# A two-layer graph network on one core: the work between the layers and ahead of the last stage put in another order

## The diff under test

The last full group's list of steps goes at two steps a batch instead of one. Six groups of hidden matmuls instead of eight stand ahead of the last turns, the rounds' counts follow pairs of the other ten, and of the first chunk's five output tiles only two are computed ahead of the second loop, in the order of tiles 4 and 3; the others, and the normalization of tiles 0 to 3, go into its first batches. The next chunk's hidden groups move to batches 3 to 7. Ahead of the last stage the mean over the nodes is formed as one row (256 columns a matmul, with one column as weights) and turned; ScalarE shares the normalization; three chunks instead of one are transposed ahead of the experts, into a buffer for each; the first output tile of a chunk waits for each hidden block instead of for all. The diff, cut to its core:

```diff
+EARLY = 6
+AHEAD = 3
...
-            if c:
-                return PS[:, 6 + u % 2, 0:D]
-            return PS[:, (6, 7, 4, 5, 5)[u], u // 4 * D:(u // 4 + 1) * D]
+            return PS[:, 6 + u % 2 if c else (6, 7, 6, 5, 4)[u], 0:D]
...
-                if 0 <= b - safe_after(hi) <= 7 + 3 * (hi - lo):
-                    out.append((g, b - safe_after(hi)))
+                per = 2 if g == NC - 1 else 1
+                for at in range((b - safe_after(hi)) * per, (b - safe_after(hi) + 1) * per):
+                    if 0 <= at <= 7 + 3 * (hi - lo):
+                        out.append((g, at))
             return out
 
         def posts_left():
 
-            return [(NC - 1, at) for at in range(NBATCH - safe_after(TURNS[NC - 1][1]), 8 + 3 * (TURNS[NC - 1][1] - TURNS[NC - 1][0]))]
+            lo, hi = TURNS[NC - 1]
+            return [(NC - 1, at) for at in range((NBATCH - safe_after(hi)) * 2, 8 + 3 * (hi - lo))]
+
+        def hid_groups(c, at):
+
+            if c == 1:
+                return range(*((0, 0), (0, 0), (0, 0), (0, 3), (3, 6), (6, 9), (9, 12), (12, 16))[at])
+            return range(2 * at, 2 * at + 2)
...
-            def f_norm(c):
-                act.wait_ge(s["f_scaled"], c + 1)
-                for u in range(TC):
+            def f_norm(c, us, scaled):
+                act.wait_ge(s["f_scaled"], scaled)
+                for u in us:
...
-                    if i < NC - 1:
-                        turned(i + 1, "fx_read", "fx_ready", xts[(i + 1) % 2], (s["hid_done"], i * groups))
-
-            f_norm(0)
+                    if i + AHEAD < NC:
+                        turned(i + AHEAD, "fx_read", "fx_ready", fxt[i + AHEAD])
+
+            f_norm(0, (TC - 1,), 1)
...
+                if b == BATCH - 1:
+                    f_norm(0, range(TC - 1), 2)
                 if c < NC and at == PHASE - 1:
-                    f_norm(c)
+                    f_norm(c, range(TC), c + 2)
...
-            for lo, hi in MEANS:
-                std(lo, hi)
-
+            def last_norm(c, scaled):
+                act.wait_ge(s["fn_scaled"], scaled)
+                for t in range(c * TC, (c + 1) * TC):
+                    act.activation(XN[:, t, :], X[:, t, :], ACT.Identity, bias=t1[:, t:t + 1],
+                                   scale=rstd[:, t:t + 1]).then_inc(s["fn_done"], 1)
+
+            std(*MEANS[0])
+            last_norm(0, 1)
+            last_norm(1, 1)
+            std(*MEANS[1], load=False)
+            turned(0, "fx_read", "fx_ready", fxt[0], at=BACK)
+            act.preload_act_table(ACT.Exp)
+            last_norm(NC - 1, 2)
 
             act.wait_ge(s["rexp_in"], 1)
             act.activation(rt[:, 1, :], rt[:, 0, :], ACT.Exp, bias=r1[:, 1:2]).then_inc(s["rexp_out"], 1)
             act.wait_ge(s["rexp_in"], 2)
             act.activation(rt[:, 5, :], rt[:, 4, :], ACT.Exp, bias=r1[:, 1:2]).then_inc(s["rexp_out"], 1)
-            turned(0, "fx_read", "fx_ready", xts[0])
+            turned(1, "fx_read", "fx_ready", fxt[1])
+            turned(2, "fx_read", "fx_ready", fxt[2], at=LATER)
...
+                    if c == 0 and u == 0:
+                        pe.wait_ge(s["f_x"], 3)
...
-            for g in range(MH):
+            for g in range(EARLY):
                 f_hid(0, g)
                 if g == 0:
                     row_of(0, 0)
             for r in turns(NC):
                 post_turn(*r)
-            for g in range(MH):
-                f_hid(0, MH + g)
-                if g in (1, 4, 7):
-                    count((1, 4, 7).index(g))
-            for n in range(2 * TC):
+            for g in range(EARLY, 2 * MH, 2):
+                f_hid(0, g)
+                f_hid(0, g + 1)
+                count((g - EARLY) // 2)
+            for at, n in enumerate((2 * TC - 2, 2 * TC - 1, 2 * TC - 4, 2 * TC - 3)):
                 f_out(0, n)
-                if n in (0, 2, 3, 5, 6):
-                    count(3 + (0, 2, 3, 5, 6).index(n))
-                if n == 7:
-                    ties_of()
+                if at < ROUNDS - MH + EARLY // 2:
+                    count(MH - EARLY // 2 + at)
+            ties_of()
...
+                if b < TC - 2:
+                    f_out(0, 2 * (TC - 3 - b))
+                    f_out(0, 2 * (TC - 3 - b) + 1)
                 if c < NC:
                     if at < MH:
-                        f_hid(c, 2 * at)
-                        f_hid(c, 2 * at + 1)
+                        for g in hid_groups(c, at):
+                            f_hid(c, g)
                     elif at < MH + 2 * TC:
                         f_out(c, at - MH)
                 t = load_tiles(NBATCH - 1 - b)
                 pe.wait_ge(s["node_src_kept"], b + 1)
-                if at == 0 and b < NC * PHASE:
+                if b == 0:
+                    pe.wait_ge(s["f_norm"], 1)
+                    pe.wait_ge(s["f_x"], 2)
+                elif b == BATCH:
+                    pe.wait_ge(s["f_norm"], TC)
...
-            for n, (lo, hi) in enumerate(MEANS):
-                pe.wait_ge(s["rstd_ready"], n + 1)
-                for t in range(lo, hi):
-                    w = P if t < NT - 1 else TAIL
-                    for k in range(KD):
-                        mm = pe.matmul(PS[:, 6 + k, 0:1], X[0:w, t, k * P:(k + 1) * P], rstd[0:w, t:t + 1],
-                                       start=(t == 0), stop=(t == NT - 1))
+            groups = 2 * MH
+
+            def turn_f(i, free=None, first=0):
+                if i in (0, 1, NC - 1):
+                    pe.wait_ge(s["fn_done"], (min(i, 2) + 1) * TC)
+                else:
+                    pe.wait_ge(s["norm_done"], NT + (i - 1) * TC)
+                turn(i, lambda u: XN[:, i * TC + u, :], "fx_read", free, first)
+
+            def mean_tile(t):
+                w = P if t < NT - 1 else TAIL
+                return pe.matmul(PS[0:1, 6, 0:D], rstd[0:w, t:t + 1], X[0:w, t, :], start=(t == 0), stop=(t == NT - 1))
+
+            def mean_drop():
+                pe.wait_ge(s["drop_ready"], 2)
+                for k in range(KD):
+                    at = PS[0:1, 6, k * P:(k + 1) * P]
+                    pe.matmul(at, drop[:, 0:1], ones[:, :], start=False, stop=False)
+                    pe.matmul(at, drop[0:TAIL, 1:2], ones[0:TAIL, :], start=False, stop=False)
+
+            pe.wait_ge(s["rstd_ready"], 1)
+            for t in range(*MEANS[0]):
+                mean_tile(t)
+            turn_f(0, (s["back_added"], NC - 1 + FREE), BACK)
+            pe.wait_ge(s["rstd_ready"], 2)
+            for t in range(*MEANS[1]):
+                if t == NT - 2:
+                    mean_drop()
+                mm = mean_tile(t)
             mm.then_inc(s["mean_done"], 1)
-            pe.wait_ge(s["drop_ready"], 2)
-            pe.matmul(PS[:, 3, 0:1], ones[:, :], drop[:, 0:1], start=True, stop=False)
-            pe.matmul(PS[:, 3, 0:1], ones[0:TAIL, :], drop[0:TAIL, 1:2], start=False, stop=True).then_inc(s["dropped_done"], 1)
+            pe.wait_ge(s["mrow_ready"], 1)
+            for k in range(KD):
+                mm = pe.matmul(PS[:, 7, k:k + 1], mrow[0:1, k * P:(k + 1) * P], ones[0:1, 0:1], start=True, stop=True)
+            mm.then_inc(s["mean_done"], 1)
             pe.wait_ge(s["mcol_ready"], 1)
             pe.wait_ge(s["r1_in"], 32)
+            pe.wait_ge(s["fx_ready"], 1)
             for k in range(KD):
-                mm = pe.matmul(PS[0:1, 7, 0:EXPERTS], mcol[:, k:k + 1], wr1[:, k, :], start=(k == 0), stop=(k == KD - 1))
+                mm = pe.matmul(PS[0:1, 3, 0:EXPERTS], mcol[:, k:k + 1], wr1[:, k, :], start=(k == 0), stop=(k == KD - 1))
             mm.then_inc(s["logit_done"], 1)
-            groups = 2 * MH
-
-            def turn_f(i):
-                pe.wait_ge(s["norm_done"], NT + (i + 1) * TC)
-                turn(i, lambda u: XN[:, i * TC + u, :], "fx_read", (s["fx_ready"], i) if i else None)
-
-            turn_f(0)
+            turn_f(1)
+            turn_f(2, first=LATER)
...
                         pe.wait_ge(s["pairw_ready"], 1)
+                        pe.wait_ge(s["fx_ready"], AHEAD)
...
-                if i < NC - 1:
-                    turn_f(i + 1)
-                pe.wait_ge(s["hid_kept"], (i + 1) * groups)
+                if i + AHEAD < NC:
+                    turn_f(i + AHEAD, (s["fx_ready"], i + AHEAD - 1) if i == 0 else (s["fx_ready"], i + AHEAD))
                 pe.wait_ge(s["w2_scaled"], 2)
                 for u in range(TC):
                     pe.wait_ge(s["y_kept"], i * TC + max(0, u - 2) + FREE)
                     for m in range(MH):
+                        if u == 0:
+                            pe.wait_ge(s["hid_kept"], i * groups + 2 * m + 1)
+                        elif u == TC // 2 and m == 0:
+                            pe.wait_ge(s["hid_kept"], (i + 1) * groups)
...
+            def f_scales(lo, hi, stats_done):
+                a = lambda x: x[:, lo:hi]
+                v.wait_ge(s["f_stat"], stats_done)
...
-            for u in range(TC):
```

(92 more changed lines are left out.)

## What the kernel has to compute

```python
# x: (3125, 256) float32; src, dst: 50000 edges sorted by dst
x = x + gat_ln_relu(layernorm(x), src, dst)         # layer 0: attention over the edges, sums by dst
x = x + mod_ffn(layernorm(x))                       # layer 0: feed-forward on the best half of the nodes
x = x + gin(layernorm(x), src, dst, edge_weight)    # layer 1: sums over the edges by src, two matmuls with batch norm
x = x + moe(layernorm(x))                           # layer 1: two experts of eight, then a layer norm

def mod_ffn(x):                                     # weights = x @ wr + br; KEPT = 1561 highest are processed
    y = gelu(x[kept] @ w1 + b1) @ w2 + b2           # 256 -> 1024 -> 256
    return x.at[kept].add(y * weights[kept])
def moe(x):                                         # the router sees only the mean over all nodes
    p = softmax(mean(x, nodes) @ Wr + br)
    p = softmax(p * minimum(1, CAPACITY / (p * 3125)))
    w, e = top_k(p, 2); w = softmax(w)
    y = sum(w[j] * (gelu(x @ W1[e[j]] + b1[e[j]]) @ W2[e[j]] + b2[e[j]]) for j in (0, 1))
    return layer_norm(y + x, gamma, beta)
```

## Where the time went without the edit

| what | before |
| --- | --- |
| time, median of 3 runs | 1812.82 us |
| profiled execution: its own time / its span | 1813.17 / 1811.5 us |
| TensorE (PE) busy | 1415.4 us, 78% |
| VectorE (DVE) busy | 1053.1 us, 58% |
| ScalarE (ACT) busy | 724.7 us, 40% |
| GpSimd (POOL) busy | 1078.0 us, 60% |
| mean granted TensorE clock (1 is full speed) | 0.869 |
| accumulating stores, L581 | 416, 1555 ns each, 647.0 us |

### Profiler output for the unedited kernel

How to read it: one execution, slowest core, us unless ns; L and a number is a source line. 1 busy time by engine, 2 the same in 40 slices (tenths; PEclk the granted TensorE clock), 3 DMA queues, 4 the chain that set the end, 5 groups by cost and what they waited for, 6 DMA issues and landing times.

```text
span 1811.5 us, 26756 instructions
## 1 busy us (share of the span) xinstructions
PE 1415.4 (78%) x6834; PEld 1166.2 (64%) x6834; DVE 1053.1 (58%) x4268; ACT 724.7 (40%) x2095; POOL 1078.0 (60%) x864
## 2 busy tenths in 40 slices
PE   4687787888888658987887888788666645789997
PEld 3566676676776546866666667666555544577886
DVE  5566877878888755555445445545544425465234
ACT  4455566475664731422422422332222222623222
POOL 1677777777777300888888888888888880000000
PEclk9788888788887869998999999899888877859999
DMA  6544444444444200666666666666666667210000
GB/s 192 169 121 120 119 122 128 120 121 122 121 123 119 76 1 1 71 71 72 71 70 72 72 71 72 71 71 71 73 70 71 71 72 232 77 46 15 15 15 28
DMA packets 127273, 154.64 MB, mean 85 GB/s; under 512 B 22392, under 2 KB 110330, under 8 KB 127130
## 3 DMA queue, kind: packets, MB, share of 16 engines
q0 software_dynamic: 80192, 111.01, 39.0%
q1 hardware_dynamic: 43732, 38.76, 6.9%
q10 hardware_dynamic: 3206, 3.20, 0.5%
HBM read 79.73 MB, written 73.18 MB: 84 GB/s over the span
## 4 chain that ended last, share of the span: by engine, by line
issue 34%; PE 33%; DVE 14%; DMA 7%; POOL 4%; ACT 4%; DVEq 2%; POOLq 0%; ACTq 0%; SPq 0%
PE PS L1020 9%; DMA sum<-R,rowid 5%; PE PS L1190 5%; DVE R L1496 5%; PE PS L1200 5%; POOL sum L581 3%; PE PS L1125 3%; DMA ht<-htab,gat 2%; DVE ht L1617 2%; PE PS L1113 2%; PE PS L975 1%; PE PS L1034 1%; PE PS L1160 1%; PE PS L1046 1%; PE PS L938 1%
## 5 line engine op out<-in xcount | busy, mean ns | idle before, releaser
L581 POOL DMA_INDIRECT sum<-R,rowid x416 | 647.0, 1555 | 236.0 <-issue 119.0
L565 POOL DMA_INDIRECT ht<-htab,gat x416 | 419.5, 1008 | 135.3 <-issue 109.2
L1113 PE MATMUL PS<-XN,R 128*128 x832 | 240.9, 440 | 175.2 <-ACT R L796 175.2
L1020 PE MATMUL PS<-ht,R 128*128 128x260 f32 x832 | 287.2, 505 | 57.6 <-DVE ht L1617 57.1
L807 ACT ACTIVATE R<-PS 128x512 f32<-128x512 f32 x208 | 124.2, 597 | 518.3 <-DMA sum<-R,rowid 490.6
L1113 PEld LDWEIGHTS PS<-XN,R 128*128 128x128 f32 x832 | 171.3, 215 | 230.2 <-issue 204.8
L1645 DVE TENSOR_TENSOR xc<-PS,key 128x512 f32<-128x512 f32 x104 | 71.9, 691 | 353.8 <-PE PS L1064 353.8
L1020 PEld LDWEIGHTS PS<-ht,R 128*128 128x128 f32 x832 | 199.0, 251 | 115.4 <-DVE ht L1617 77.1
L725 ACT ACTIVATE ht<-ht 128x64 f32<-128x64 f32 x832 | 209.9, 334 | 3.4
L1496 DVE TENSOR_TENSOR R<-PS,R 128x260 f32 x416 | 177.3, 426 | 29.2 <-PE PS L1020 14.2
L1064 PEld LDWEIGHTS PS<-ident,key 128*128 128x128 f32 x832 | 128.6, 220 | 8.8 <-issue 0.4
(11 more groups left out here) (300 smaller groups left out, 1975.4 us busy)
## 6 DMA issues: line engine op xcount, KB each, us to landing
sum<-zero SPq DMA_DIRECT2D x26, 384.0 KB
ht<-htab,gat POOLq DMA_INDIRECT x416
sum<-R,rowid POOLq DMA_INDIRECT x416, 3.8
R<-sum SPq DMA_DIRECT2D x9, 640.0 KB, 9.7
R<-in_L_ffn_W_dram SPq DMA_DIRECT2D x2, 2048.0 KB, 10.5
ht<-sum SPq DMA_DIRECT2D x6, 640.0 KB, 9.6
htab<-R SPq DMA_DIRECT2D x4, 650.0 KB, 3.5
X<-in_x_dram ACTq DMA_DIRECT2D x4, 640.0 KB, 10.0
```

The source lines that it names most:

```text
L565: pool.indirect_dma_start(G[j][:, u, :], None, htab, bass.IndirectOffsetOnAxis(ap=gat[j][:, u:u + 1], axis=0)).then_inc(gathered[j], 16)
L581: pool.indirect_dma_start(sum1, bass.IndirectOffsetOnAxis(ap=rowid[b % RING][:, u:u + 1], axis=0), M[b % 2][:, u, :], None, compute_op=ALU ...
L1020: pe.matmul(PS[:, 4 + u, 0:MSG], edge_node[j][:, u, :], G[j][:, u, :], start=True, stop=True).then_inc(s["tile_summed"], 1)
L1113: mm = pe.matmul(sum_slot(u), node_src[h][:, u, :], XN[:, ds(t[u], 1), :], start=True, stop=True)
```

## A guess before measuring

It took a chain through TensorE's queue to set the end between the layers, with GpSimd pacing the stores after it. 1812.8 less 20 (between the layers) less 9 (last stage) gives 1784 us, expected 1770 to 1798.

## Measured

The kernel now needs 1.6% less time.

1783.82 us (median of 4 runs, 1781.96 to 1785.75) against 1813.24 us for the kernel before, run beside it: ratio 0.9835, 95% interval 0.9822 to 0.9848. That is 29.4 us less. The profiled executions have spans of 1782.9 and 1811.5 us.

The account below looks back on a forecast made before the run.

Parts of the forecast that it names:

- Two steps a batch: hidden matmuls 4 us sooner: Between the layers: shortening the steps left after the first loop starts the hidden matmuls an estimated 4 us sooner.
- Two groups of hidden matmuls fewer ahead of the last turns, and the search's rounds at VectorE's pace: 10 us sooner to the ties: Between the layers: two fewer groups save 2 us; rounds at about 2.6 us each bring ties an estimated 8 us sooner.
- One tile's normalization instead of five: 7 us: Between ties and first neighbour-sum matmul: one tile's normalization stands ahead instead of five, taking 7 of 15.2 us.
- Crowded first batches cost 1 to 2 us: In the loop of accumulating stores: the three output tiles moved inside may starve the stores for 1 to 2 us.
- The row-wise mean, 7 us: Ahead of the last stage: 50 passes of 256 columns replace 100 one-column matmuls; mean ends near 1608, not 1615.3, us.
- Two transpositions and a wait out of the expert loop, 2 to 3 us: Expert loop: two of four 1.09 us transpositions leave, with a 0.5 us wait at its end: 2 to 3 us.
- The forecast's feared outcome: Slower, 1818 us: row-wise mean stays at 0.50 (losing 3 us), moved steps and crowding outweigh early start; slower's chance 0.03.

## Afterwards

### Why the prediction was right

The prediction was 1784 us, 20 us from the stretch between the layers and 9 us from the last stage, and 1783.82 us was measured, 29.4 us below the kernel before. Direction, place and size were right, but that the total came within 1 us is partly luck: by the traces the stretch between the layers gave 18.0 us at the last store and not 20, the last stage 12.1 and not 9, of which 2.1 us are a difference in clock that the change need not have caused, and 1.5 us were lost in between.

**Main cause: the accumulating stores start 20.0 us sooner.** GpSimd's first store to the table starts at 703.1 us instead of 723.1 us. All 416 take about 1.55 us each, ordinarily with 0.30 us between, before and after, so the last store's start moves with the first, by 18.0 us. With only the edits between the layers the kernel took 1794.92 us against 1811.15; with only those of the last stage 1803.31 against 1815.33. That is 16.2 and 12.0 us, and the product of the ratios, 0.9842, lies within the interval of the whole change's (0.9822 to 0.9848). On why no other queue could take these stores, the Trainium skill, "DMA: Bandwidth & Descriptors", section "SWDGE vs HWDGE vs iDMA", states that a transfer that accumulates is issued from GpSimd only; no run here tried another.

Term by term:

- *Two steps a batch: hidden matmuls 4 us sooner.* Right. VectorE's moved steps push the last sum of the first loop from 624.5 to 637.6 us, yet the serial tail behind it shrinks by more, and the hidden matmuls begin 4.5 us sooner. With one step a batch again they began 4.2 us later. The same list does not start them at the same time in every execution, though: in five traces with two steps a batch they began at 647.7 to 651.7 us, in three with one step at 653.2 to 655.4. The means differ by 4.6 us.
- *Two groups of hidden matmuls fewer ahead of the last turns, and the search's rounds at VectorE's pace: 10 us sooner to the ties.* The sum is near, its parts are not. The stretch from the first hidden matmul to the ties fell by 9.0 us, but with the old places of the rounds and eight groups, and nothing else undone, it grew by only 5.5. The other 3.5 us go with a part that this step did not count: only four half-tiles of output matmuls stand in TensorE's in-order queue ahead of the ties, instead of eight. How they divide if the outputs are put back first was not run.
- *One tile's normalization instead of five: 7 us.* Right: the stretch between the ties and the first neighbour sum fell from 15.2 to 8.7 us, by 6.5 us, and the chain shows where. VectorE's sums and statistics took 1.0 us instead of 5.3, ScalarE's normalization 1.0 instead of 3.0. What the step did not name is the output matmuls that were deferred with them. With all five output tiles and their normalization back ahead of the loop, behind the earlier ties, that stretch grew to 21.4 us and the kernel took 1796.57 us: three output tiles of 4.3 us each, 12.8 us together, go through TensorE first, the longer normalization behind them adds 1.7 us, and VectorE's work on the ties, 1.8 us, is hidden behind the matmuls. Once the ties come early, it is these matmuls that would hold the first sum back. So this step and the one before were 17 us together and 15.5 us were measured; undone alone, the deferral was worth 12.7 us of the way to the first sum and the rounds with the two groups 5.5, so their gains overlap.
- *Crowded first batches cost 1 to 2 us.* About right, at the low end: the run of stores lasts 2.0 us longer, and some 1 us of it is crowding. In its first 60 us the gaps beyond 0.30 us add up to 1.3 us after and 0.4 before; 0.8 and 0.4 us of them stand ahead of the second and third batch. With the outputs ahead of the loop these gaps were back at 0.2 us and the run at 773.5 us. The rest need not be crowding: with only the last stage's edits, and the middle of the kernel before, the early gaps were 0.3 us and the run still took 775.6 us.
- *The row-wise mean, 7 us.* Right, and by the mechanism named. One-column matmuls back to back kept the granted clock at 0.50, 1.2 GHz, for 21 us, at 215 ns each; in the stretch of 256-column matmuls it was 0.89 on average, and the mean with the first chunk's transposition and the corrections took 15.3 us (1575.9 to 1591.2) instead of 22.6 (1592.7 to 1615.3). The first expert matmul follows the second layer 6.9 us sooner. With the column mean put back alone, the stretch to the router's product took 8.5 us more, at 0.50, and the kernel took 1791.53 us. The Trainium skill, "TensorE: Matmul & The Clock Gate", section "What's actually happening", gives these two levels, 1.2 and 2.4 GHz, and says that activity releases the lower one. The traces agree on the levels, with 0.50 and 1.00 seen in steady stretches; that TensorE is busy was not enough here, since it was busy in all of 21.0 us of one-column matmuls (1593 to 1614 us before) and stayed at 0.50.
- *Two transpositions and a wait out of the expert loop, 2 to 3 us.* Right as far as it went: 2 times 1.09 us and 0.5 us. The loop is 5.2 us shorter; most of the rest is that its first sixteen matmuls took 4.7 us instead of 6.8. That is not owed to the change with any certainty: of six profiled executions with the new expert loop three had 4.7 us and three 6.2, and the two with the old loop had 6.3 and 6.8.

Against these stand 1.5 us lost between the last store and the end of the layer's two matmuls, where no instruction was changed: TensorE's first eight matmuls there took 4.63 us instead of 4.01, the transposition behind them 1.40 instead of 1.09, and the eighty of the second matmul were busy for 24.7 us instead of 24.2. In the six other traces the eight took 4.1 to 4.6 us and the eighty 23.2 to 24.7, so this is scatter between executions as far as the runs show. The forecast's feared outcome, a clock that stays at 0.50 through the new mean, did not come.

### What to carry to other kernels

Where one engine issues a long, evenly paced run, look at what stands between its last prerequisite and its first instruction: every microsecond taken out there, on whatever engine, moves the whole run. In an in-order queue the work that the next reader does not need is as costly as the work it does need, so defer matmuls as well as normalizations, and price a step by undoing it alone, with the caution that two steps on one chain share their gains: here 12.7 and 5.5 us undone alone, 15.5 us together. A reduction by one-column matmuls is better turned so that it streams many columns; here that took 8.5 us off and raised the granted clock.

### What the runs showed of the hardware that was not expected

- The clock at the experts' start differs between traces whose instructions there are the same. In the whole change the twenty transpositions took 2.4 us and the first sixteen matmuls 4.72 us, all at the granted 1.00. With only the pace of an earlier list altered the clock fell from 1.00 to 0.50 within the transpositions (0.50 from 1598.0 to 1601.0 us, 4.07 us for the twenty), was back at 1.00 in the pause behind them, and was at 0.50 again from 1605 to 1608 us, so that the sixteen took 6.24 us. That the edit has no part in this 1.5 us is likely, but not shown, since each kernel has one trace.
- After 25 us at 0.50, in which TensorE ran one-column matmuls and ten transpositions, twenty transpositions ran from 1597.3 to 1601.8 us, still at 0.50 up to 1601.5; from 1602.0 us the granted clock was 1.00.
- The same run of 416 stores lasted between 773.5 and 776.8 us from first to last start in eight profiled executions, and kernels whose lists in it are the same differ by 2 us.
